# Experts' numbers packed eight to a register, and three late stages of a fused kernel written out

### What does this kernel compute?

```python
# attention: out_t = sum_n sm[n] * block_out[n];  y = out @ W_out.T;  h = h + y
pooled = x.mean(axis=1)                       # x = layernorm(h)
gate = softmax(pooled @ gate_w.T)
top_w, top_i = top_k(gate, 2)
top_w = top_w / (top_w.sum(-1) + 1e-8)
Wd, bd, Wu, bu = down_w[top_i], down_b[top_i], up_w[top_i], up_b[top_i]
h1 = gelu(einsum('bsd,bkcd->bksc', x, Wd) + bd[:, :, None, :], approximate=False)
h1 = h1 * top_w[:, :, None, None]
out = einsum('bksc,bkdc->bsd', h1, Wu) + (top_w[:, :, None] * bu).sum(1)[:, None, :]
# result: h + out
```

### What was edited?

The chosen experts' numbers (0 to 7) no longer travel through DRAM. The host's table of the numbers 0 to 7 gets eight more columns, that hold the powers of 8 on the places of eight sequences each; one product on PE gives for each choice k eight integers of 24 bits, each of which holds the numbers of eight sequences, and DVE copies them off PSUM. Each engine loads such an integer once for eight sequences and takes a number out of it by a shift and a mask. The loops of attention's output stage, of the expert stage and of the output stage become Python loops, so that every turn stands in the program.

```diff
-        iota_sb = sb(after, "iota_sb", [B, E])
+        PACK = 8
+        iota_sb = sb(after, "iota_sb", [B, E + B // PACK])
...
-                with eng.Fori(1, NG // 2 - 1) as i:          # attention's output stage, ACT, DVE, PE
+                for i in range(1, NG // 2 - 1):
-                    with sp.Fori(2, NG // 2) as i:           # the same on SyncE
+                    for i in range(2, NG // 2):
-                    with pool.Fori(1, NG // 2) as i:         # the same on POOL
+                    for i in range(1, NG // 2):
...
-            idx_row = sb(ctx, "idx_row", [1, 2 * B], U32)
+            idx_row = sb(ctx, "idx_row", [1, 2 * (B // PACK)], I32)
-                @block.sync
-                def _(sp):
-                    sp.wait_ge(topx_ready, 1)
-                    sp.dma_start(topi, topx[:, 0:2]).then_inc(topi_out, 16)
-                    sp.wait_ge(topi_out, 16)
-                    sp.dma_start(idx_row[:], topi.rearrange("b k -> (b k)").unsqueeze(0)).then_inc(idx_row_in, 16)
-                    sp.wait_ge(idx_row_in, 16)
...
+                    pe.wait_ge(topf_ready, 1)
+                    for k in range(2):
+                        mm = nc.tensor.matmul(ps[0:1, 7, k * (B // PACK):(k + 1) * (B // PACK)], topf[:, k:k + 1],
+                                              iota_sb[:, E:E + B // PACK], start=True, stop=True)
+                    mm.then_inc(packed_ps, 1)
                     pe.wait_ge(hot_ready, 1)
...
                     nc.vector.tensor_copy(denseT[:], ps[0:E, 1, 0:B]).then_inc(denseT_ready, 1)
+                    dve.wait_ge(packed_ps, 1)
+                    nc.vector.tensor_copy(idx_row[:], ps[0:1, 7, 0:2 * (B // PACK)])
                     dve.wait_ge(cols_ps, 1)
...
-            def experts(engine, b, n, k):
-                _, values = nc.values_load_multi_w_load_instructions(
-                    idx_row[:].rearrange("o (b k) -> o b k", k=2)[:, ds(b, n), k], engines=[engine],
-                    min_val=0, max_val=E - 1)
-                return values
+            def expert_of(engine, k):
+                packed = {}
+
+                def expert(b):
+                    q = b // PACK
+                    if q not in packed:
+                        _, values = nc.values_load_multi_w_load_instructions(
+                            idx_row[:, k * (B // PACK) + q:k * (B // PACK) + q + 1], engines=[engine],
+                            min_val=0, max_val=E ** PACK - 1)
+                        packed[q] = values[0]
+                    return (packed[q] >> (3 * (b % PACK))) & (E - 1)
+
+                return expert
...
-                    for b, chosen in enumerate(choose(0, LEAD)):    # DVE; POOL and ACT in the same way
-                        stage(b, b, chosen, None)
-                    rows_of_batch(dve, step, choose)
+                    for b in range(LEAD):
+                        stage(b, b, expert(b), None)
+                    for b in range(B):
+                        if b > 0:
+                            evacuate(b - 1, (b - 1) % SL)
+                        if b + LEAD < B:
+                            stage(b + LEAD, (b + LEAD) % SL, expert(b + LEAD), freed(b))
...
-                with act.Fori(1, NG // 2) as i:              # output stage, ACT and PE
+                for i in range(1, NG // 2):
-                with dve.Fori(0, NG // 2) as i:              # DVE
+                for i in range(NG // 2):
-                with sp.Fori(0, NG) as g:                    # SyncE
+                for g in range(NG):
...
-        "iota8": np.tile(np.arange(E, dtype=np.float32), (B, 1)),
+        "iota8": np.concatenate([np.tile(np.arange(E, dtype=np.float32), (B, 1)),
+                                 np.kron(np.eye(B // 8), float(E) ** np.arange(8)[:, None])], 1).astype(np.float32),
```

More of the change, by code:

```diff
@@ L75, in early_fusion_kernel @@
     sq_d = nc.dram_tensor("sq_dram", [B, T + 1, P], F32).ap()
-    topi = nc.dram_tensor("top_index_dram", [B, 2], U32).ap()
     with ExitStack() as whole:
@@ L1283, in early_fusion_kernel @@
             ubT = sb(ctx, "ubT", [P, DK, B])
-            idx_row = sb(ctx, "idx_row", [1, 2 * B], U32)
+            idx_row = sb(ctx, "idx_row", [1, 2 * (B // PACK)], I32)
             pooled_step, glog_ps, gate_step = sem("pooled_step"), sem("glog_ps"), sem("gate_step")
             pooledT_ps, hot_ready, hotT_ready = sem("pooledT_ps"), sem("hot_ready"), sem("hotT_ready")
-            nmax_ready, gate_exp, topx_ready, topi_out, idx_row_in = (sem("nmax_ready"), sem("gate_exp"),
-                                                                     sem("topx_ready"), sem("topi_out"),
-                                                                     sem("idx_row_in"))
+            nmax_ready, gate_exp, topf_ready, packed_ps = (sem("nmax_ready"), sem("gate_exp"), sem("topf_ready"),
+                                                           sem("packed_ps"))
             dense_ready, dense_ps, denseT_ready, cols_ps = (sem("dense_ready"), sem("dense_ps"),
@@ L1356, in _ @@
                     link(nc.vector.max_index(topx[:], top8[:], glog[:]))
-                    nc.vector.tensor_copy(topf[:], topx[:, 0:2]).then_inc(topx_ready, 1)
-                    dve.wait_ge(topx_ready, 1)
+                    nc.vector.tensor_copy(topf[:], topx[:, 0:2]).then_inc(topf_ready, 1)
+                    dve.wait_ge(topf_ready, 1)
                     for k in range(2):
-                        ins = nc.vector.tensor_scalar(hot[:, k, :], iota_sb[:], topf[:, k:k + 1], None, ALU.is_equal)
+                        ins = nc.vector.tensor_scalar(hot[:, k, :], iota_sb[:, 0:E], topf[:, k:k + 1], None, ALU.is_equal)
                     ins.then_inc(hot_ready, 1)
@@ L1388, in early_fusion_kernel @@
             LEAD = 5
-            PICK = 4
             wd_st = reuse("s k e c", SL, DK, 2, C)
@@ L1411, in column, with freed @@
                 return a[:, ds(b, 1)]
-            def freed(b, row):
-                return None if row is not None and row + LEAD < SL else b + (LEAD + 1 - SL)
+            def freed(b):
+                return None if b + LEAD < SL else b + (LEAD + 1 - SL)
             def up_operands(b, s, k, e):
@@ L1419, in up_operands @@
                         twcol[rows, ds(b, 1)])
[L1421 to L1436, removed]
             with nc.Block() as block:
@@ L1440, in _ @@
                 def _(pool):
-                    def choose(b, n):
-                        return list(experts(mybir.EngineType.Pool, b, n, 1))
+                    expert = expert_of(mybir.EngineType.Pool, 1)
                     def stage(b, s, e, before):
@@ L1448, in stage @@
                         nc.gpsimd.tensor_tensor(slot, weights, top.to_broadcast([C, D]), ALU.mult).then_inc(wu_pool, 1)
[L1450 to L1456, removed]
+                    for b in range(LEAD):
+                        stage(b, b, expert(b), None)
+                    for b in range(B - LEAD):
+                        stage(b + LEAD, (b + LEAD) % SL, expert(b + LEAD), freed(b))
                 @block.vector
                 def _(dve):
-                    def choose(b, n):
-                        return list(experts(mybir.EngineType.DVE, b, n, 0))
+                    expert = expert_of(mybir.EngineType.DVE, 0)
                     def stage(b, s, e, before):
@@ L1474, in evacuate @@
                             column(ubT[:, 1], b), None, ALU.add).then_inc(out_read_dve, 1)
[L1476 to L1480, removed]
-                    for b, chosen in enumerate(choose(0, LEAD)):
-                        stage(b, b, chosen, None)
-                    rows_of_batch(dve, step, choose)
+                    for b in range(LEAD):
+                        stage(b, b, expert(b), None)
+                    for b in range(B):
+                        if b > 0:
+                            evacuate(b - 1, (b - 1) % SL)
+                        if b + LEAD < B:
+                            stage(b + LEAD, (b + LEAD) % SL, expert(b + LEAD), freed(b))
                     evacuate(B - 1, 1)
@@ L1499, in evacuate @@
                             ACT.Identity, bias=column(ubT[:, 0], b)).then_inc(out_read_act, 1)
-                    def choose(b, n):
-                        return list(experts(mybir.EngineType.Activation, b, n, 1))
+                    expert = expert_of(mybir.EngineType.Activation, 1)
                     def stage(s, e):
                         nc.scalar.activation(*down_operands(s, 1, e), ACT.Copy).then_inc(wd_act, 1)
[L1508 to L1517, removed]
-                    gelu(0, 0)
-                    rows_of_batch(act, step, choose)
+                    for b in range(LEAD):
+                        stage(b, expert(b))
+                    gelu(0, 0)
+                    for b in range(B):
+                        if b + 1 < B:
+                            gelu(b + 1, (b + 1) % SL)
+                        if b > 0:
+                            evacuate(b - 1, (b - 1) % SL)
```

(16 more changed lines are left out.)

### What does the profiler show before the change?

The page is one execution under the profiler, slowest core; times in us unless marked ns, Lnnn a source line. Parts: engine busy times, 40 slices in busy tenths (PEclk is TensorE's granted clock), DMA queues, the critical chain, the costliest instruction groups (busy, mean ns, idle before and its releaser), DMA issues. The chain is left out here.

```text
span 1740.4 us, 40216 instructions
## 1 busy us (share of the span) xinstructions
PE 1494.0 (86%) x13269; PEld 1005.5 (58%) x13269; DVE 1411.4 (81%) x2265; ACT 836.5 (48%) x1490; POOL 1167.9 (67%) x835
## 2 busy tenths in 40 slices
PE   7999999828898888988888888888888886797875
PEld 5666666415555555555555555555555554565764
DVE  4777776547989999899999999999999997686655
ACT  1454555413444444444444444444444443465567
POOL 6544540008888888888888888888888885672430
PEclk9999999958999999999999999999999998898997
DMA  3243332364456556545655665565646542430008
GB/s 127 68 102 107 86 108 80 104 146 77 101 116 111 102 119 124 98 101 111 125 103 112 119 122 100 116 121 100 111 115 122 101 101 66 125 104 4 1 0 217
DMA packets 194911, 177.23 MB, mean 102 GB/s; under 512 B 76333, under 2 KB 179880, under 8 KB 185148
## 3 DMA queue, kind: packets, MB, share of 16 engines
q1 hardware_dynamic: 186700, 171.81, 45.1%
q10 hardware_dynamic: 2928, 2.25, 0.7%
q0 software_dynamic: 5120, 1.05, 0.5%
HBM read 138.76 MB, written 48.73 MB: 108 GB/s over the span
## 5 line engine op out<-in xcount | busy, mean ns | idle before, releaser
L847 POOL TENSOR_TENSOR keep<-S,route 128x1024 f32<-128x1024 f32 x288 | 566.0, 1965 | 0.0
L844 POOL TENSOR_TENSOR decayed<-S,brep 128x512 f32<-128x512 f32 x288 | 372.9, 1295 | 178.6 <-DVE S L1008 147.5
L938 PE MATMUL ps<-delta,KV 16*128 16x128 f32 x4608 | 414.6, 296 | 80.6 <-ACT ps L868 63.7
L938 PEld LDWEIGHTS ps<-delta,KV 16*128 16x128 f32 x4608 | 312.3, 186 | 271.9 <-issue 198.7
L872 ACT ACTIVATE ps<-ps 128x512 f32<-128x512 f32 x288 | 167.6, 582 | 469.5 <-PE ps L938 469.5
L1008 DVE TENSOR_TENSOR S<-ps,keep 128x1024 f32<-128x1024 f32 x288 | 352.6, 1224 | 26.8 <-issue 0.9
L1002 DVE TENSOR_TENSOR ps<-ps,route 128x1024 f32<-128x1024 f32 x288 | 352.1, 1222 | 0.1
L868 ACT ACTIVATE ps<-decayed 128x512 f32<-128x512 f32 x288 | 173.3, 602 | 136.5 <-POOL decayed L844 134.3
L909 PE MATMUL ps<-S,held 128*32 128x128 f32 x4640 | 201.9, 292 | 36.6 <-DVE S L1008 14.0
L926 PE MATMUL ps<-zero 128*128 128x512 bf16 x576 | 223.6, 388 | 0.0
L992 DVE TENSOR_TENSOR ps<-ps,S 128x512 f32<-128x512 f32 x288 | 202.3, 702 | 22.6 <-PE ps L926 12.6
(11 more groups left out here) (180 smaller groups left out, 1709.5 us busy)
## 6 DMA issues: line engine op xcount, KB each, us to landing
brep<-beta_dram SPq DMA_DIRECT2D x280, 256.0 KB, 4.8
kvb_dram<-opb SPq DMA_DIRECT2D x144, 96.0 KB
route<-route_dram SPq DMA_DIRECT2D x72, 128.0 KB, 2.8
out_dram<-held SPq DMA_DIRECT2D x36, 256.0 KB, 3.2
parts_dram<-wtok_sb SPq DMA_DIRECT2D x18, 384.0 KB, 4.6
keyT_dram<-kT SPq DMA_DIRECT2D x18, 256.0 KB, 2.4
KV<-kvb_dram SPq DMA_DIRECT2D x288, 16.0 KB
KV<-kvb_dram SPq DMA_DIRECT2D x36, 128.0 KB
```

The source lines that it names most:

```text
L844: nc.gpsimd.tensor_tensor(decayed[:, X], S[:, at(1, X)], brep[:, (r // 2) % 2, r % 2, X * UNIT:(X + 1) * UNIT], ALU.mult).then_inc(decayed ...
L847: nc.gpsimd.tensor_tensor(grouped(keep[:, of_half(X)]), grouped(S[:, of_half(X)]), weight(r, 1, X), ALU.mult).then_inc(keep_ready, 1)
L938: mm = nc.tensor.matmul(ARG[a][X][:, u * P:(u + 1) * P], KV[32 * c:32 * c + 16, r // TG, r % TG, 2 * X + m, :], delta[32 * c:32 * c + 16, ...
```

### What were the times without the change?

| what | value |
|---|---|
| median of three runs | 1743.0 us |
| the profiled execution: its own time / its span | 1742.19 us / 1740.4 us |
| PE, DVE, POOL, ACT busy over the span | 86%, 81%, 67%, 48% |
| instructions | 40216 |
| attention's output stage, about | 1478 to 1592 us |
| gate stage, about | 1592 to 1604 us |
| expert stage, about | 1604 to 1693 us |
| output stage, about | 1693 to 1740.4 us |
| hardware DMA queue, over the span | 171.81 MB |

### What happened to the run time?

Change in run time: -1.5%.

With the change the kernel takes 1715.16 us (median of four runs, 1711.55 to 1718.72), before it 1742.39 us on the same chip: 0.9848 of the time, 95% interval 0.983 to 0.9866, or 27 us less.

What follows compares the result with a forecast made beforehand. The last 250 us were taken as three loops and a short serial stage, each bound differently: PE in attention's output, register work in the experts, SyncE's loop in the output. 2 + 2.5 + 9 + 3.5 = 17 us, 1743 to 1726 us, range 1714 to 1739.

Steps and rivals of the forecast that it cites:

- Attention's output stage: 94 us stage bound by PE, busy 89.25 us; loop branches sit only in the missing 5 us: 2 us saved.
- The gate stage and the way to the experts: After the gate's last vector instruction: product and PSUM copy replace DRAM transfers, a register load stays; 2.5 us saved.
- The output stage: Final stores: SyncE's loop holds back issue, 1.05 us each against 0.625; DMA engines, busy 0.76, cap the gain; 3.5 us saved.
- The expert stage: 89 us stage, PE busy 70.34: reloads, addresses and branches shrink, half of PE's 18.7 us idle goes; 9 us saved.
- The way to the other side: Output stage and experts: instruction fetch, shift and mask cost 10 us each over loops, giving 1760 us; chance of slower 0.07.

### Why was the prediction right, and where its sum was off?

Forecast were 1726 us with a range of 1714 to 1739; measured were 1715.16 us, at the edge of the range. The direction was right, and register work on the engines that feed PE and SyncE's loop were named rightly as what the change removes. One term of the sum was sized at less than half. That the range held is in part luck: the stages that the change touches became 30.2 us shorter in the profiled pair, which taken off 1743 us gives 1712.8 us, outside the range.

- Attention's output stage, forecast to gain 2 us since PE was busy 89 of 94 us: it gained 2.2 us (106.4 to 104.2 us). With the numbers packed and all loops kept it took 106.7 us, so the gain is the loops'.
- The gate stage and the way to the experts, forecast to gain 2.5 us: the small product and the copy off PSUM cost nothing (7.6 us before and after), and the way from the gate's last copy to the first expert copy went from 4.4 to 1.2 us, 3.2 us less. With the numbers packed and the loops kept it is 1.2 us too, with the loops written out and the numbers still sent through DRAM 4.0 us: it is the transfer through DRAM and the load of five registers that went.
- The output stage, forecast to gain 3.5 us since SyncE issued a store each 1.05 us (1.08 us, counted over the 35 intervals between 36 issues) though one took 0.625 us: it gained 3.0 us. With SyncE's loop alone put back into the changed kernel the stage took 46.1 us in place of 43.6 us, so that step was right. The forecast also held that the DMA engines, busy 0.76 of the stage, cap the gain. That isn't shown: their share stayed at 0.76 while they moved 217 GB/s in place of 200, and what the chain of waits of the changed kernel consists of is ACT's copies (69% of the stage).
- The expert stage, forecast to gain 9 us: it gained 21.8 us (89.1 to 67.3 us). This is the term that was mis-sized: "I expect half of PE's 18.7 us idle to go: 9 us." It lumped reloads, addresses and branches together and supposed that half of the work stays, since shift and mask do. But the idle time of PE was not spread thin: it came in stops, most of them 1.2 to 1.6 us long and once every four sequences, where ACT and DVE loaded and checked four registers in one piece (0.89 + 0.66 us on ACT, 0.95 + 0.82 us on DVE). The packed load takes 0.28 us on ACT for eight sequences, and PE has enough in hand to run over it. Shift and mask did stay, as up to two register operations for each number, of 38 ns on ACT and 45 ns on DVE (medians), and PE doesn't wait for them. So 16.7 us of PE's idle time went, and its busy time fell too, from 70.4 to 65.3 us for the same 512 records.

Those 5.1 us of busy time can be estimated from the rows of PE. A group of four products adds 0.49 us while PE runs without a gap. At a stop the last group before it counts for its full 0.65 us and the first behind it for 0.57 us, 0.24 us more for the pair; before had 14 such stops and after has one, which makes about 3.1 us. The rest is TensorE's clock: from 1632.5 to 1637.0 us, behind the longest stop, it was granted at 0.62 and PE got through 26 records, while at 1.00 the changed kernel got through 39 in a stretch of the same length, which makes about 1.6 us. So by this estimate nearly all of it comes from the stops and from the lower clock behind one of them.

The main cause of the measured 27 us is therefore the load of four numbers at once on the engines that feed PE. With the numbers packed and all loops kept the expert stage took 70.9 us, 18.2 us less than before, and the kernel 1719.7 us against 1745.0 us. With the loops written out but the numbers still loaded in groups of four it took 82.6 us, 6.5 us less, and the kernel 1727.8 us. That the piece matters and not the sum is shown by the written-out kernel with the same 64 numbers loaded one by one (70.7 us), by four (82.6 us) and by eight (91.0 us, of which 3.3 us are a lower granted clock behind two of its stops). The loops are the second cause: 9.6 us of the stage with numbers loaded in groups of four at the same place, ahead of a step's gelu and evacuations (89.1 us with loops, 79.5 us written out), at most 3.6 us once the loads are short (70.9 against 67.3 us, with packed numbers). What in a loop costs this isn't shown.

The way to the other side, that thousands of instructions that run once would be fetched too slowly while the stores fill the DMA engines, didn't show. In the output stage of the changed kernel the instruction queue moved 0.02 MB of 9.46 MB, in one packet, and in the expert stage, where it moved 0.16 MB, PE was idle for 2.0 us in all. In the output stage ACT's copies follow one another nearly without a gap. Here is its part of the chain of waits (start, length, what):

```profile
1677.40 19.54 ACT held L1545 x20
1696.94 0.04 issue
1696.99 1.98 PE ps L1561 x8
1698.97 0.02 issue
1698.99 7.89 ACT held L1545 x8
```

Twenty copies fill 19.54 us. Before, the chain of the same stage consisted of pieces of at most a few copies with up to 0.95 us of issue (idle time without a releaser in the profile) between them.

The forecast was for the median, and the profiled pair alone would have misled a little: its stages gained 30.2 us and its spans 23.5 us, since the untouched scan ended 6.7 us later in the profiled execution of the changed kernel.

### What carries over to other kernels?

Where an engine that feeds the critical one loads register values, look at how long the longest piece of such work is, and at how much work the critical engine has in hand, not at the share of the time that it takes: pieces under what is in hand cost little, longer ones cost nearly their excess each time. Here DVE's piece took about 1.8 us with four numbers and 3.5 us with eight, and PE stopped for 0.7 and 2.7 us, so PE had about 1 us in hand. A long stop can also bring a lower clock behind it: it did so behind two of the six stops of 2.7 us or more with eight numbers, and behind the one of 1.9 us before the change. Load one value at a time, close to its use, or pack small numbers into one. A forecast should ask at which moments the critical engine is idle: regular stops of one length point to one event, and may go whole, as 16.7 of 18.7 us did here. Lengths of stages between the same instructions settle differences that the scatter of whole spans hides.

### What did the hardware show that was not expected?

A load of registers from SBUF took ACT 0.276 us for one number, 0.89 us for four and 1.716 us for eight (medians of the written-out kernels): (1.716 - 0.276) / 7 = 0.206 us for each further register. The Trainium skill's page "Runtime: NRT & Kernel Launch", section "Instruction fetch mechanics", gives about 200 ns a register. It says so of register loads from HBM; the source here is SBUF, and the traces show nearly the same, 206 ns.

DVE's copy of the down weights took 306 ns on the mean before and 416 ns after, and single copies take between 0.21 and 0.63 us; in the kernel that loads the numbers one by one it is DVE's scaling of the up weights that lengthens, from 413 to 618 ns. Long ones were seen while POOL scaled its half of the up weights: in the changed kernel a copy that began at 1640.44 us, 0.03 us before POOL did, took 0.20 us, and one that began at 1642.31 us, within POOL's 0.70 us from 1642.14 us, took 0.60 us. The Trainium skill's page "GPSIMD Engine Reference", section "Specifications", says that POOL shares its SBUF interfaces with VectorE, with contention for VectorE's instructions that run in a 2-port perf mode or have two inputs in SBUF. Whether the copy is such an instruction no trace shows, and no run here took POOL's work away, so this reading is only argued.
